# Attention of a language-model tower: position and maximum in the last channel's place, heads in pairs, a causal mask as a product

**Profiler page.** How to read it: one execution, slowest core, us unless ns; L and a number is a source line. 1 busy time by engine, 2 the same in 40 slices (tenths; PEclk the granted TensorE clock), 3 DMA queues, 4 the chain that set the end, 5 groups by cost and what they waited for, 6 DMA issues and landing times. The chain is left out here.

```text
span 3553.3 us, 88316 instructions
## 1 busy us (share of the span) xinstructions
PE 2966.0 (83%) x28561; PEld 2089.4 (59%) x28561; DVE 2285.6 (64%) x5376; ACT 1634.5 (46%) x3895; POOL 1679.9 (47%) x2294
## 2 busy tenths in 40 slices
PE   1000398898879999999999999999799999999998
PEld 1000374476447777777777777777555555555555
DVE  2444317823867766666666766667477777777776
ACT  0000016613655666666666666666433333333333
POOL 4777407812862333333333333333256666665666
PEclk9999999999989999999999999999899999999999
DMA  3000110010000000000000000000166666666665
GB/s 85 18 18 18 25 43 1 0 33 18 0 0 2 3 4 3 3 3 3 4 4 3 3 4 3 4 4 3 52 218 228 223 221 216 224 221 226 217 218 195
DMA packets 100177, 246.16 MB, mean 69 GB/s; under 512 B 47834, under 2 KB 63779, under 8 KB 99804
## 3 DMA queue, kind: packets, MB, share of 16 engines
q1 hardware_dynamic: 87882, 231.54, 18.8%
q0 software_dynamic: 8192, 6.63, 1.0%
q10 hardware_dynamic: 3730, 3.26, 0.4%
HBM read 232.31 MB, written 8.40 MB: 68 GB/s over the span
## 5 line engine op out<-in xcount | busy, mean ns | idle before, releaser
L845 POOL TENSOR_TENSOR a_probs<-a_probs 100x100 f32<-100x100 f32 x1024 | 402.9, 396 | 981.2 <-ACT a_probs L889 981.1
L953 DVE TENSOR_REDUCE a_block_max<-a_max_ps 100x3 f32<-100x300 f32 x1024 | 474.4, 467 | 331.3 <-PE a_max_ps L1040 319.8
L1224 POOL TENSOR_TENSOR m_weighted<-m_weighted,m_gate_bc 128x400 f32<-128x400 f32 x384 | 430.5, 1127 | 403.9 <-ACT m_weighted L1309 403.9
L889 ACT ACTIVATE a_probs<-a_score_ps 100x300 f32<-100x300 f32 x1024 | 422.5, 420 | 266.6 <-PE a_score_ps L1062 253.5
L1371 DVE SCALAR_TENSOR_TENSOR m_weighted<-m_h,moe_neg_b,m_gate_bc 128x400 f32<-128x400 f32 x640 | 392.0, 630 | 220.8 <-PE m_h L1492 217.9
L506 PE MATMUL conv<-x_stream,circulant 100*100 (+1 forms) x1024 | 224.1, 396 | 350.5 <-PEq L258 343.9
L1492 PE MATMUL m_h<-m_xt,moe_w_pairs 64*128 64x400 f32 x2048 | 457.5, 536 | 0.6
L1309 ACT ACTIVATE m_weighted<-m_h,moe_b_sb 128x400 f32<-128x400 f32 x384 | 227.5, 593 | 444.3 <-PE m_h L1492 444.2
L506 PEld LDWEIGHTS conv<-x_stream,circulant 100*100 100x100 f32 x1024 | 189.2, 187 | 384.8 <-issue 350.8
L1511 PE MATMUL m_y_ps<-m_weighted,moe_w_sb 128*64 128x200 f32 x4096 | 399.6, 337 | 0.0
L1060 PE MATMUL a_score_ps<-a_gs,a_x 128*100 128x200 f16 x2048 | 398.0, 253 | 0.0
(11 more groups left out here) (172 smaller groups left out, 5585.8 us busy)
## 6 DMA issues: line engine op xcount, KB each, us to landing
m_gate_bc<-gate_dram SPq DMA_DIRECT2D x256, 800.0 KB, 4.2
circulant<-kernels SPq DMA_DIRECT2D x32, 312.5 KB
out<-m_result SPq DMA_DIRECT2D x64, 100.0 KB
found<-in_item_emb,index POOLq DMA_INDIRECT x256, 2.5
table_cols_sb<-in_table_cols ACTq DMA_DIRECT2D x4, 468.8 KB
gate_dram<-m_gate_rows SPq DMA_DIRECT2D x64, 25.0 KB, 3.9
table_cols_sb<-a_max_rows SPq DMA_DIRECT2D x64, 9.4 KB, 1.9
moe_w_sb<-in_w SPq DMA_DIRECT2D x1, 512.0 KB
```

Of the source, the lines that this page charges most:

```text
L845: pool.tensor_tensor(probs[:, i % 8, 3 * T:4 * T], probs[:, i % 8, T:S], probs[:, i % 8, S:3 * T], ALU.add).then_inc(blocks_added, 1)
L889: act.activation(probs[:, i % 8, 0:3 * T], score_ps[:, i % 2, 0:3 * T], ACT.Exp).then_inc(probs_done, 1)
L953: dve.tensor_reduce(block_max[:, s % 2, s // 2, :], max_ps[:, s % 2, 0:3 * T].rearrange("p (k t) -> p k t", k=3), AX.X, ALU.max).then_inc( ...
L1224: pool.tensor_tensor(weighted[:, e % 8], weighted[:, e % 8], gate_bc[:, e], ALU.mult)\
```

**Old kernel.**

| what | value |
|---|---|
| time, median of three | 3554.32 us (3553.0 to 3560.87) |
| the profiled execution, its span | 3555.11 us, 3553.3 us |
| TensorE busy over the span | 2966.0 us (83%) |
| VectorE, ScalarE, GpSimd busy | 2285.6, 1634.5, 1679.9 us |
| TensorE busy in 0 to 250 us (embedding) | 16.8 us |
| TensorE busy in 250 to 1430 us | 914.0 us |
| TensorE busy in 1060 to 1080 us (attention filling) | 15.4 of 20 us, granted clock 0.63 |
| TensorE busy in 2600 to 3550 us (experts) | 928.7 us |

**Reference program.**

```python
h = tok_tower(x)                                   # embedding, 2 x (filter, feed-forward)
h = h + attn(layernorm(h))                         # no weight, no bias in this layernorm
h = h + experts(layernorm(h))

def attn(x, Wq, Wk, Wv, Wo, bo):                   # x: 128 x 200 x 64, H = 8 heads, D = 32
    q, k, v = (heads(x @ W) for W in (Wq, Wk, Wv))
    wei = einsum('bhtd,bhsd->bhts', q, k) / sqrt(D)
    wei = wei + slopes[:, None, None] * (s - t)    # slopes 2^-1 .. 2^-8
    wei = where(s <= t, wei, -inf)
    out = einsum('bhts,bhsd->bhtd', softmax(wei), v)
    return merge(out) @ Wo + bo
```

**Modification.** In the normalised input, the last channel (which follows from the others, since they sum to zero) makes room. It holds the position in the high copy and 1 in the low copy; the other weights' last row is subtracted, and the last row of the folded weights holds the slope. The maximum goes by DMA into the last row of `gs`. So biases and maximum come with the head's own products; what is left of the table is a causal mask, added to two of the three blocks. Heads go in pairs, 8 slots to a unit, in one reduction and one exponential over both banks. The normalisation's root moves from GpSimd to ScalarE, the eight half-tile transposes become four, the output is turned back by two transposes.

```diff
-        probs = sb("probs", [T, 8, 4 * T])
+        probs = sb("probs", [T, 2 * NH, 4 * T])
-        proj = ps("proj", [128, 2, 512])
+        g_ps, misc = ps("g_ps", [128, 512]), ps("misc", [128, 512])
-        slots = 2 * NH
+        slots = NH
...
             def _(pool):
+                pool.memset(xn[:, :, :, 1, C - 1:C], 1.0).then_inc(set_up, 1)
...
+                pool.affine_select(mask[:], mask[:], pattern=[[-1, T]], compare_op=ALU.is_ge, fill=NEG, base=0,
+                                   channel_multiplier=1).then_inc(placed, 1)
...
+                            pool.tensor_tensor(blocks(j)[:, :, 3], blocks(j)[:, :, 1], blocks(j)[:, :, 2], ALU.add)\
+                                .then_inc(blocks_added, 1)
...
             def _(act):
...
+                    for p in range(slots):
...
+                        if key_pair(p, has):
...
+                            act.wait_ge(score_full, 8 * u.n + j + 1)
...
+                            act.activation(probs[:, 2 * j:2 * j + 2, 0:3 * T], score_ps[:, :, 0:3 * T], ACT.Exp)\
+                               .then_inc(probs_done, 1)
+                        if p == 1 and has(4, units):
+                            invert(0)
+                        if p == 3 and has(2, units):
+                            values(0)
...
+                        if p == 5 and has(4, units):
+                            invert(1)
+                        if p == 6 and has(2, units):
+                            values(1)
+                        if p == 6 and has(0, units):
+                            act.wait_ge(squares_done, f + 1)
...
+                            act.activation(log_var[:], squares[:, f.parity], ACT.Ln, bias=eps[:, 0:1]).then_inc(log_var_done, 1)
...
+                        if projection(p, has):
...
+                            act.activation(gs[:, u.parity, h], g_ps[:, 0:PT], ACT.Copy, scale=1.0 / WS).then_inc(g_high, 1)
...
             def _(dve):
...
+                        if projection(p, has):
...
                             dve.wait_ge(g_high, 8 * u.n + h + 1)
...
+                            dve.scalar_tensor_tensor(out=low, in0=g_ps[C:2 * C, 0:PT], scalar=1.0 / WS, in1=low,
                                                      op0=ALU.mult, op1=ALU.subtract).then_inc(g_low, 1)
+                        if has(2, units):
+                            dve.wait_ge(max_full, 8 * a.n + p + 1)
...
+                            dve.tensor_reduce(block_max[:, :, p, :],
+                                              max_ps[:, :, 0:3 * T].rearrange("p b (k t) -> p b k t", k=3),
+                                              AX.X, ALU.max).then_inc(max_done, 1)
...
             def _(pe):
...
-                            mm = turn_twice(pe, proj[:, 1, j * T:(j + 1) * T], xn[:, n.parity, j, :], g)
+                            mm = pe.transpose(misc[:, j * T:(j + 1) * T], xn[:, n.parity, j].rearrange("p k c -> p (k c)"),
+                                              g.ident[0:T, 0:T])
...
-                        pe.matmul(out, g.ident_ones[0:T, :], g.table_rows[:, h, :], start=True, stop=False)
+                        if h or later(2, 1):
+                            pe.wait_ge(max_done, 8 * a.n + h)
+                        for q in range(2):
+                            pe.matmul(max_ps[:, q, 0:3 * T].rearrange("p (k t) -> p k t", k=3)[:, 0:3:2],
+                                      g.ident_ones[0:T, :], bcast(mask[:].unsqueeze(1), [T, 2, T]),
+                                      start=True, stop=False, skip_group_check=True)
...
+                        if j or later(stage, 1):
+                            pe.wait_ge(probs_done, 8 * u.n + j)
+                        for k in range(2):
+                            h = 2 * (j % 4) + k
+                            pe.matmul(score_ps[:, k, 0:3 * T].rearrange("p (k t) -> p k t", k=3)[:, 0:3:2],
+                                      g.ident_ones[0:T, :], bcast(key_mask[:].unsqueeze(1), [T, 2, T]),
+                                      start=True, stop=False, skip_group_check=True)
...
-                        for j in range(PAIR):
-                            mm = pe.matmul(back_ps[:, j, :], y[:, j * T:(j + 1) * T], g.fold[:, 0, :], start=True, stop=True)
+                        for j in range(2):
+                            mm = pe.transpose(misc[0:T, j * 2 * C:(j + 1) * 2 * C], y[:, j * T:(j + 1) * T], g.ident[:])
                         mm.then_inc(back_full, 1)
 
+                    for p in range(slots):
+                        if key_pair(p, has):
+                            key_rows(*key_pair(p, has))
+                        if p == 0 and has(4, units):
+                            weigh(0)
+                        if p == 0 and has(3, units):
+                            turn_maxima()
+                        if p == 1 and has(1, units):
+                            turn()
+                        if p == 3 and has(2, units):
+                            values(0)
+                        if p == 4 and has(4, units):
+                            weigh(1)
+                        if p == 5 and has(2, units):
+                            values(1)
+                        if p == 7 and has(4, units):
+                            out_project()
+                        if projection(p, has):
+                            project(*projection(p, has))
                         if has(2, units):
+                            query_rows(p)
+                        if p == 7 and has(4, units):
                             turn_back()
```

More of the change, by code:

```diff
@@ L815, in both, with key_pair, projection, blocks @@
             return slice(b * S, (b + 1) * S)
[L817 to L826, removed]
+        def key_pair(p, has):
+            stage, j = (3, p - PAIR_LAG) if p >= PAIR_LAG else (4, p - PAIR_LAG + slots)
+            return (stage, j) if has(stage, units) else None
+        def projection(p, has):
+            stage, h = (2, p + 1) if p + 1 < slots else (1, 0)
             return (stage, h) if has(stage, units) else None
-        whole = [(WHOLE, 3, 0), (WHOLE + 4, 3, 1), (WHOLE - 8, 4, 2), (WHOLE - 4, 4, 3)]
+        def blocks(pair):
+            return probs[:, 2 * pair:2 * pair + 2, :].rearrange("p h (k t) -> p h k t", t=T)
         with nc.Block() as block:
@@ L834, in _ @@
             def _(pool):
-                ln.setup(pool, set_up)
-                pool.memset(row_max[:], 0.0).then_inc(set_up, 1)
-                pool.wait_ge(set_up, 3)
-                def step(unit, has, later):
[L840 to L849, removed]
+                pool.memset(eps[:], 1e-5).then_inc(set_up, 1)
+                pool.memset(xn[:, :, :, 1, C - 1:C], 1.0).then_inc(set_up, 1)
+                pool.memset(mask[:], 0.0).then_inc(set_up, 1)
+                pool.memset(key_mask[:], 0.0).then_inc(set_up, 1)
+                pool.iota(places[:], pattern=[[0, 2], [0, 2], [T, 2]], base=0, channel_multiplier=1).then_inc(set_up, 1)
+                pool.wait_ge(set_up, 5)
+                pool.affine_select(mask[:], mask[:], pattern=[[-1, T]], compare_op=ALU.is_ge, fill=NEG, base=0,
+                                   channel_multiplier=1).then_inc(placed, 1)
+                pool.affine_select(key_mask[:], key_mask[:], pattern=[[1, T]], compare_op=ALU.is_ge, fill=NEG, base=0,
+                                   channel_multiplier=-1).then_inc(placed, 1)
+                pool.tensor_copy(xn[:, :, :, 0, C - 1:C], places[:].unsqueeze(3)).then_inc(placed, 1)
+                def step(unit, has, later):
+                    for p in range(slots):
+                        if key_pair(p, has):
+                            stage, j = key_pair(p, has)
+                            pool.wait_ge(probs_done, 8 * unit(stage).n + j + 1)
+                            pool.tensor_tensor(blocks(j)[:, :, 3], blocks(j)[:, :, 1], blocks(j)[:, :, 2], ALU.add)\
+                                .then_inc(blocks_added, 1)
                 run_steps(pool, units + 4, 8, units, step, ways=4)
@@ L890, in step @@
[L890 to L918, removed]
-                                    act.wait_ge(heads_done, 4 * u.n + q - 1)
-                                act.activation(inv_sum[:, q % 2], log_sum[:, q % 2], ACT.Exp, scale=-1.0)\
-                                   .then_inc(inv_done, 1)
@@ L922, in step @@
-                        if s == 9 and has(0, units):
-                            if later(0, 2):
-                                act.wait_ge(ln.squares_summed, f - 1)
-                            ln.square(act, f)
-                        if s == 12 and has(4, units):
-                            act.wait_ge(y_full, c + 1)
-                            if later(4, 1):
-                                act.wait_ge(back_full, c.n)
-                            act.activation(y[:], proj[:, 1, 0:PT], ACT.Identity, bias=g.y_bias[:, 2:3]).then_inc(y_done, 1)
+                                act.wait_ge(score_full, 8 * u.n - 11 + h // 2)
@@ L935, in _, with divide @@
```

(91 more changed lines are left out.)

223 lines of the change are left out of this document (126 added, 97 removed).

**Estimate beforehand.** TensorE was taken as busy 287.7 of 300 us in attention; units falling from 23.0 to 21.5 us save 1.5 us times 64, 96 us, less about 5 us: 3554 - 91 is 3463 us, between 3392 and 3545 us.

**Outcome.** The kernel now needs 0.59% more time.

The kernel after takes 3577.02 us (3575.46 to 3580.73, four runs) against 3556.03 us for the kernel before (3553.0 to 3560.87, four runs): a ratio of 1.0059, 95% interval 1.0042 to 1.0077. It is 21 us slower, where 91 us less were forecast. The profiled execution has a span of 3573.4 us. The mean granted clock over a whole run (0.93 or 0.98, in both kernels) doesn't explain it: the kernel after took 3576.74 us at 0.977 and 3575.46 to 3580.73 us at 0.925 to 0.927.

What follows compares the result with a forecast made beforehand.

Steps and rivals of the forecast that it cites:

- The unit before, taken as 23.0 us: Attention stage before the change: 694 maxima in 1,000 us, 16 to a unit of four tiles, make 23.0 us a unit.
- the chain through ScalarE and VectorE: Attention slots where TensorE has little else (about 1.5 us): exponential, copy, low part and reduction, over 2.5 us, end last.
- The work removed from TensorE: Attention: mask products of 200 columns save 1.5 us a unit; with cheaper turning back and in, some 2.1 us.
- The strongest way to the other side: Attention: the chain ends last in nearly every slot; 23.7 us a unit, 3600 us; slower by over 0.2% had 0.13.
- The ends: Attention stage: setting up masks and positions and the longer filling give back about 5 us.

**Why the prediction was wrong.**

**The main cause.** The kernel got 21 us slower because the attention's loop, whose body is four units long, turns back 13 times, and each turn costs 6.4 us after and 3.6 us before: 37 us more, with some 5 us more at the stage's ends and in the experts. Against that stand only 11 us gained in the 64 units of four tiles (a unit is timed here without a turn) and 11 us gained ahead of the attention. With a body of eight units the kernel after took 3531.4 us and the kernel before 3530.4 us: with half the turns the loss is gone. And the units gained only 0.17 us each, though about 2.6 us of work were taken from TensorE in each, because TensorE now waits some 2.5 us a unit (by its records) for VectorE's low part of the next projection and its reduction of the maxima. With that reduction shortened from 0.78 to 0.37 us the kernel took 3484.2 us, 93 us less than the changed kernel.

**The unit before, taken as 23.0 us: the step that failed.** The prediction took 23.0 us from a count of the reductions in 1,000 us, turns of the loop included. The unit after was then laid out slot by slot, with no turn in it, as 21.5 us, and the two were subtracted: 1.5 us times 64, 96 us. Like with like, from one mark a unit, the unit was 22.15 us before and is 21.98 us after. Of the 1.33 us that the difference was wrong by, 0.85 us come from the base, and 0.48 us from the chain through ScalarE and VectorE, which was made too short. That the turns themselves could change was not considered at all, and they settled the sign. In all the forecast was off by 112 us: some 54 us by the base, 31 by the chain, 37 by the turns and 5 at the ends, less 16 because the 5 us for setting up and filling came out as 11 us gained.

**The work removed from TensorE: right, and a little more than forecast.** 2.1 us a unit were named. By the timelines, from one start to the next, a mask product takes 0.09 us where the bias product took 0.14 (32 times, 1.6 us), turning back 0.22 us in place of 0.76, turning in 0.36 in place of 0.84: about 2.6 us. But only part of it counts: with the mask products widened to 300 columns again, the unit grew by 0.84 of the 1.5 us put back, and the kernel by 50 us.

**The chain through ScalarE and VectorE: the mechanism right, its weight put in the wrong link.** Copy, low part and reduction do hold back the next product for the maxima, and the durations were right (0.50, 0.58, 0.78 us). The prediction saw it above all behind both inversions and behind the logarithm. The two slots behind the inversions do have the longest waits, but three more have one, and in the slot behind the logarithm TensorE waits for nothing. With the copy moved ahead of inversion, values and logarithm the kernel took 3528.9 us, 48 us less, 0.65 us a unit. VectorE's share weighs more (93 us for the shorter reduction): low part and reduction stand in series whichever comes first (with the reduction first the kernel took 3574.5 us, the same), and undoing the pairs in the maxima alone gave 3542.3 us.

**The strongest way to the other side: the number by luck.** It was that the chain ends last in nearly every slot, also beside the weighing, with 23.7 us a unit and 3600 us. The mean rate after is just that, 338 reductions in 1,000 us, eight a unit, 23.7 us; yet the chain ends last in five slots of eight, and not beside the weighing, the unit is 21.98 us, and the rest is the turns. A number that fits does not prove its mechanism.

**The ends: 5 us to be given back; 11 us were gained.** The prediction counted 5 us for setting up and for a longer filling. The masks and positions take 1.3 us on GpSimd, and from the attention's start to the first transpose of maxima it takes 27.4 us, where it took 31.4. The tables that fell away were not priced: ScalarE issued loads for 46.6 us before its first copy, now for 37.8 us, and the gather at the start is held up for 25.7 us in place of 34.2. That the one brings the other is read from the waits and wasn't tried.

**What to carry to other kernels.**

Take the rate of a steady unit from one mark that comes once in each unit, interval by interval, and not from a count over a long window: the long intervals show what the loop's turns cost, and a model without turns can only be held against the short ones. When work is taken from the engine that bounds, draw the waits that are left between it and the next engine; here the pair, without a second buffer, put a whole sequence (copy 0.50, low part 0.58, reduction 0.78 us) between two products. A turn has a price of its own: a longer loop body alone brought 46 us here, and 23 us in the kernel before. And look at what the bounding engine does first behind a turn of the loop: here it was the weighing, and the projection that the others wait for came 5.0 us behind the pause, where it had come 0.9 us behind it. To put the projection first is the next thing to try; no run here did.

**What the runs showed of the hardware.**

A turn of a loop whose body is four units long costs TensorE a pause that averages 2.3 us in the kernel before and 3.5 us in the kernel after, and with a body of eight units it is no longer (10.1 us in 5 turns, 2.0 us each, before; 16.9 us in 5 turns, 3.4 us each, after). The Trainium skill, "Advanced Engine Details and Errata", section "Control Flow Timing", gives about 108 ns for a compare-and-branch; the pauses here are some twenty times that and more, so it isn't the branch alone, and what it is the profile doesn't show.

At each such pause the granted clock of TensorE fell to its lower level (0.50, 1.2 GHz), between 1.8 us ahead of the pause's end and 1.6 us behind it, for 3.4 us in all 13 turns before, and after for 6.8 us in 10 of 13 and for 3.4 us in three; there 31 recorded products of the weighing took 2.56 us, where 32 take 1.23 us in other units. The Trainium skill, "TensorE: Matmul & The Clock Gate", part 1, says that the half rate is the default which activity releases; the trace agrees in so far as the clock fell at the pauses and rose again while products ran.

VectorE's write of the normalised input (100 x 504 elements, two inputs in SBUF) and GpSimd's sum of two blocks (100 x 200, also in SBUF) hold each other up, and the one that starts first keeps its time. In the kernel after the sum starts 0.07 us ahead: it takes 0.61 us and the write 1.08 us. With the maxima bank by bank the sum starts 0.16 us ahead, and the write takes 0.99 us. With ScalarE's copy moved, the write starts 0.19 us ahead: it takes 0.68 us and the sum 0.96 us; with the reduction ahead of the low part 0.68 and 1.13 us, with masks of 300 columns 0.68 and 1.05 us, with the reduction shortened 0.68 and 0.85 us. The instructions are the same in all of them.
